# Mask bias on quarters of the array and products of zeros in the tail of a transformer-layer kernel

### What does this kernel compute?

```python
def _mha(q_in, k_in, v_in, ..., mask):
    q = (q_in @ qw + qb).reshape(b, sq, NHEAD, hd).transpose(0, 2, 1, 3)
    ...
    scores = jnp.einsum('bhqd,bhkd->bhqk', q, k) / jnp.sqrt(jnp.float32(hd))
    if mask is not None:
        scores = jnp.where(mask == 0, jnp.float32(-1000000000.0), scores)
    attn = jax.nn.softmax(scores, axis=-1)
    out = jnp.einsum('bhqk,bhkd->bhqd', attn, v)
    ...
x = _layernorm(tgt + _mha(tgt, tgt, tgt, ..., tgt_mask), g1, be1)
x = _layernorm(x + _mha(x, memory, memory, ..., None), g2, be2)
x = _layernorm(x + (jax.nn.relu(x @ w1 + b1) @ w2 + b2), g3, be3)
# linear attention
Q_phi, K_phi = jax.nn.elu(x), jax.nn.elu(key)
KV = jnp.einsum('bnd,bne->bde', K_phi, value)
Z = 1.0 / (jnp.einsum('bnd,bd->bn', Q_phi, K_phi.sum(axis=1)) + ATTN_EPS)
x = x + jnp.einsum('bnd,bde->bne', Q_phi, KV) * Z[..., None]
...                                   # the last layernorm
```

### What does the change do?

The identity product of 128 x 128 that opened each of the two banks becomes four products of 64 x 64 quarters, two to a bank. For the quarters off the diagonal the bias is kept a second time with its halves swapped, so the mask inputs, their int32 tiles and the bf16 biases double in size. In the last three iterations (i = 8, 9, 10) TensorE is given 69 products of zeros, 128 x 128 by 512 columns, at named places in the slots: the table's key is the slot counted from iteration 8 and the place in it.

```diff
@@ -138,10 +138,10 @@
         max_is_j = sb("max_is_j", [P, JJ])
         max_is_u = sb("max_is_u", [P, UNITS])
         unit_sel = sb("unit_sel", [P, UNITS, P], BF16)
-        mask_q_i = sb("mask_q_i", [P, S], I32)
-        mask_k_i = sb("mask_k_i", [P, S], I32)
-        bias_q = sb("bias_q", [P, S], BF16)
-        bias_k = sb("bias_k", [P, S], BF16)
+        mask_q_i = sb("mask_q_i", [P, RG, S], I32)
+        mask_k_i = sb("mask_k_i", [P, RG, S], I32)
+        bias_q = sb("bias_q", [P, RG, S], BF16)
+        bias_k = sb("bias_k", [P, RG, S], BF16)
         neg_half = sb("neg_half", [P, G])
         warm = sb("warm", [P, G])
         zeros_b = sb("zeros_b", [P, P], BF16)
@@ -373,15 +373,24 @@
 
         @block.tensor
         def _(pe):
-            def keep_busy(n):
+            def keep_busy(n, bank=s2_ps[0]):
 
                 for _ in range(n):
-                    nc.tensor.matmul(s2_ps[0][:, :], zeros_b[:], zeros_b[:].unsqueeze(1).to_broadcast([P, RH, S]),
+                    nc.tensor.matmul(bank[:, :], zeros_b[:], zeros_b[:].unsqueeze(1).to_broadcast([P, RH, S]),
                                      start=True, stop=True, skip_group_check=True)
 
             pe.wait_ge(M["blank_set"], 1)
             keep_busy(7)
             pe.wait_ge(M["w_first"], 16)
+
+            def add_bias(banks, bias):
+
+                for c in range(RG):
+                    for r in range(RG):
+                        rows = slice(RP * r, RP * (r + 1))
+                        nc.tensor.matmul(banks[r][RP * c:RP * (c + 1), :], id_b[rows, rows],
+                                         bias[rows, int(c != r), :].unsqueeze(1).to_broadcast([RP, RH, S]),
+                                         start=True, stop=False, skip_group_check=True)
 
             def query_major(kind, b, g, job, h):
 
@@ -392,9 +401,7 @@
                     wait_reuse(pe, M["maxt_ready"], job)
                 wait_reuse(pe, M["max_done"], job * UNITS + RG * h)
                 if kind == "s":
-                    for r in range(RG):
-                        nc.tensor.matmul(s1_ps[r][:, :], id_b[:], bias_q[:].unsqueeze(1).to_broadcast([P, RH, n]),
-                                         start=True, stop=False, skip_group_check=True)
+                    add_bias(s1_ps, bias_q)
                 for uu in range(2):
                     u = 2 * h + uu
                     for jj in range(JJ):
@@ -418,9 +425,7 @@
                 n = KLEN[kind]
                 wait_reuse(pe, M["exp_done"], job * UNITS + RG * h)
                 if kind == "s":
-                    for r in range(RG):
-                        nc.tensor.matmul(s2_ps[r][:, :], id_b[:], bias_k[:].unsqueeze(1).to_broadcast([P, RH, S]),
-                                         start=True, stop=False, skip_group_check=True)
+                    add_bias(s2_ps, bias_k)
                 for uu in range(2):
                     u = 2 * h + uu
                     for r in range(RG):
@@ -549,6 +554,20 @@
                     last = nc.tensor.matmul(bank[:, b * (D + 1):(b + 1) * (D + 1)], phi_q[:, b, :], kv_sb[:, b, :],
                                             start=True, stop=True)
                 last.then_inc(full("la"), 1)
+
+            TAIL_BLANKS = {(0, "y"): 3, (0, "pv"): 2, (0, "end"): 2,
+                           (1, "scores"): 8, (1, "y"): 3, (1, "pv"): 1, (1, "end"): 2,
+                           (3, "y"): 2, (3, "pv"): 2, (3, "att"): 1, (3, "proj"): 2, (3, "end"): 2,
+                           (4, "scores"): 2, (4, "y"): 2, (4, "pv"): 2, (4, "att"): 2, (4, "proj"): 2, (4, "end"): 3,
+                           (5, "scores"): 6, (5, "y"): 2, (5, "end"): 3,
+                           (6, "scores"): 2, (6, "y"): 4, (6, "pv"): 2, (6, "end"): 2,
+                           (7, "scores"): 5}
+
+            def blanks(i, k, at):
+
+                slot = 4 * (i - NG) + k
+                if (slot, at) in TAIL_BLANKS:
+                    keep_busy(TAIL_BLANKS[slot, at], (s2_ps if slot < 2 else s1_ps)[0])
 
             def light_work(i, k, u):
 
@@ -603,11 +622,14 @@
                         keep_busy(28)
                     if prev:
                         times_v(i, *prev, 1)
+                    blanks(i, k, "scores")
                     if nxt:
                         query_major(*nxt, 0)
                     if cur:
                         key_major(*cur, 0)
+                    blanks(i, k, "y")
                     light_work(i, k, 0)
+                    blanks(i, k, "pv")
                     if prev:
                         post_transpose_pv(*prev)
                     light_work(i, k, 1)
@@ -617,10 +639,12 @@
                         query_major(*nxt, 1)
                     if static(i) and i == NEXT and k == 3:
                         keep_busy(7)
+                    blanks(i, k, "att")
                     if prev:
                         post_transpose_att(*prev)
                     if cur:
                         key_major(*cur, 1)
+                    blanks(i, k, "proj")
                     if prev:
                         post_project(*prev)
                     light_work(i, k, 2)
@@ -630,6 +654,7 @@
                         transpose_max(nxt[3])
                     light_work(i, k, 3)
                     light_work(i, k, 4)
+                    blanks(i, k, "end")
 
             run_iterations(iteration)
 
@@ -1101,8 +1126,8 @@
         "x_t": x.reshape(b // G, G, s, d).transpose(0, 3, 1, 2),
         "ctx_n": c,
         "ctx_t": c.reshape(b // G, G, sk, d).transpose(0, 3, 1, 2),
-        "mask_q": mask,
-        "mask_k": mask.T,
+        "mask_q": np.stack([mask, np.roll(mask, s // RG, axis=0)], axis=1),
+        "mask_k": np.stack([mask.T, np.roll(mask.T, s // RG, axis=0)], axis=1),
         "weights": np.stack(blocks, axis=1),
         "cols": np.stack(columns, axis=1),
         "rows": np.stack(rows),
```

### What does the profiler show before the change?

How to read it: one execution, slowest core, us unless ns; L and a number is a source line. 1 busy time by engine, 2 the same in 40 slices (tenths; PEclk the granted TensorE clock), 3 DMA queues, 4 the chain that set the end, 5 groups by cost and what they waited for, 6 DMA issues and landing times.

```text
span 306.2 us, 7952 instructions
## 1 busy us (share of the span) xinstructions
PE 257.2 (84%) x2850; PEld 158.1 (52%) x2850; DVE 189.7 (62%) x601; ACT 152.9 (50%) x370; POOL 115.9 (38%) x226
## 2 busy tenths in 40 slices
PE   8869659889999999999999999999999884876830
PEld 4324325455565557655765576557555653743620
DVE  6055264777748884887488758875896545344131
ACT  3004424565757465746584657475755563363220
POOL 5020230123225372437343734382438155333635
PEclk9997997999999999999999999999999978695685
DMA  3390212121211122112211221112110001000000
GB/s 106 101 259 0 60 32 77 35 61 34 80 49 29 35 79 62 32 34 76 61 34 35 71 65 31 36 47 62 31 36 20 14 0 35 19 10 2 17 0 17
DMA packets 28622, 14.45 MB, mean 47 GB/s; under 512 B 8024, under 2 KB 28200, under 8 KB 28584
## 3 DMA queue, kind: packets, MB, share of 16 engines
q1 hardware_dynamic: 27576, 13.55, 15.8%
q10 hardware_dynamic: 1008, 0.40, 0.5%
HBM read 5.33 MB, written 1.05 MB: 21 GB/s over the span
## 4 chain that ended last, share of the span: by engine, by line
PE 61%; DVE 17%; SPq 6%; issue 5%; DMA 4%; POOL 3%; ACT 2%; POOLq 0%; DVEq 0%; ACTq 0%
PE proj_ps L486 10%; PE av_ps L456 9%; DVE neg_max L817 6%; SPq L295 6%; PE proj_ps L520 6%; PE s_ps L422 4%; PE s_ps L404 4%; PE s_ps L428 4%; PE post_ps L476 4%; PE s_ps L396 4%; PE s_ps L438 3%; PE post_ps L472 3%; DMA cq_wide<-cq_lo 2%; DMA w_sb<-in_weights 2%; DVE att L847 2%
## 5 line engine op out<-in xcount | busy, mean ns | idle before, releaser
L655 ACT ACTIVATE probs<-s_ps 128x512 f32<-128x512 f32 (+1 forms) x128 | 71.9, 592 | 62.1 <-PE s_ps L438 62.1
L817 DVE TENSOR_REDUCE neg_max<-s_ps 128x4 f32<-128x512 f32 (+1 forms) x128 | 68.5, 577 | 41.9 <-PE s_ps L404 41.9
L1017 POOL TENSOR_SCALAR var_e<-mv 128x1 f32<-128x1 f32 x32 | 7.1, 223 | 101.1 <-DVE mv L868 101.1
L396 PE MATMUL s_ps<-bias_q,id_b 128*128 128x512 bf16 x64 | 20.1, 396 | 9.4 <-DVE neg_max L817 4.1
L486 PE MATMUL proj_ps<-x_t,w_sb 128*128 128x256 f32 x80 | 25.8, 447 | 0.6 <-issue 0.6
L438 PE MATMUL s_ps<-max_x,unit_sel 64*128 64x256 bf16 (+1 forms) x256 | 25.2, 276 | 0.0
L661 ACT COPY av_sb<-av_ps 128x256 f32<-128x256 f32 x32 | 11.7, 364 | 24.4 <-PE av_ps L456 24.4
L833 DVE TENSOR_TENSOR max_x<-s_ps,max_is_j 128x256 bf16<-128x256 bf16 x32 | 13.6, 425 | 14.4 <-PE s_ps L413 14.4
L1026 POOL TENSOR_TENSOR y_g<-y_n,row_sb 128x128 f32<-128x128 f32 x32 | 14.5, 454 | 18.3 <-DVE y_n L874 18.3
L456 PE MATMUL av_ps<-probs,v_aug_c 77*32 77x128 f32 x512 | 21.1, 287 | 0.0
L456 PE MATMUL av_ps<-probs,v_aug_s 128*32 128x128 f32 x512 | 20.6, 279 | 0.2 <-ACT probs L655 0.2
(11 more groups left out here) (110 smaller groups left out, 505.4 us busy)
## 6 DMA issues: line engine op xcount, KB each, us to landing
xt_in<-in_x_t SPq DMA_DIRECT2D x8, 128.0 KB, 2.3
sq_wide<-sq_hi SPq DMA_DIRECT2D x32, 32.0 KB, 1.9
sq_wide<-sq_lo SPq DMA_DIRECT2D x32, 32.0 KB, 1.9
x_all<-in_x SPq DMA_DIRECT2D x8, 128.0 KB, 2.3
cq_wide<-cq_hi SPq DMA_DIRECT2D x32, 32.0 KB, 1.9
cq_wide<-cq_lo SPq DMA_DIRECT2D x32, 32.0 KB, 1.9
out<-o_all SPq DMA_DIRECT2D x8, 128.0 KB, 1.9
sk_rows<-sk_hi SPq DMA_DIRECT2D x14, 64.0 KB, 1.9
```

The costliest lines, as they stand in the source:

```text
L396: nc.tensor.matmul(s1_ps[r][:, :], id_b[:], bias_q[:].unsqueeze(1).to_broadcast([P, RH, n]), start=True, stop=False, skip_group_check=True)
L655: nc.scalar.activation(probs[0:n, h, r, :, :, :].rearrange("p u j n -> p (u j n)"), s2_ps[r][0:n, :], ACT.Exp, scale=SCALE).then_inc(M["ex ...
L817: nc.vector.tensor_reduce(neg_max[:, b, r, RH * h:RH * (h + 1)], scores, AX_X, ALU.max, negate=True).then_inc(M["max_done"], 1)
```

### What were the times without the change?

| what | value |
|---|---|
| median of 3 runs | 307.82 us (305.79 to 308.09) |
| the profiled execution | 308.05 us, span 306.2 us |
| busy: TensorE, VectorE, ScalarE, GpSimd | 257.2, 189.7, 152.9, 115.9 us |
| TensorE busy in 240:250, 250:260, 260:270 us | 8.06, 5.75, 9.01 us |
| TensorE busy in 270:280, 280:290, 290:300 us | 7.30, 6.71, 3.13 us |
| granted clock in these six stretches | 0.91, 0.84, 0.73, 0.78, 0.54, 0.80 |

### What was expected?

The prediction took a chain of waits not TensorE alone, though TensorE is busy over nine tenths of the steady part. It summed 307.8 - 6.7 (bias) - 3 (zeros) = 298 us and predicted 298.5 us, range 292 to 305.5.

### Did it help?

New time over old: 0.9675, so faster.

The changed kernel takes 298.22 us (median of 4 runs, 296.94 to 299.63) against 307.95 us for the kernel before in the same comparison: ratio 0.9675, 95% interval 0.9628 to 0.9721. The profiled execution took 296.94 us with a span of 295.0 us, 11.2 us less than the span before.

What follows compares the result with a forecast made beforehand.

Steps and rivals of the forecast that it cites:

- The price of a bias pair: Mask-bias identity products at L396 and L422: four overlapping quarters cut a pair from 0.54 to about 0.30 us, saving 0.24 us.
- four of the eight pairs: Steady iteration: two pairs at L396 and two at L422 are on the chain of waits, 0.54 to 0.60 us each.
- the other four: Steady iteration: the remaining identity pairs only lengthen the wait for the DMA, so quartering them saves nothing.
- the shadow of the DMA: Cross-attention query leg: four pairs run while queries are spread, ending with a 3.22 us transfer the next product awaits.
- How often: Steady part: four pairs on the chain in about seven full iterations, 28 x 0.24 = 6.7 us saved.
- The tail: Last iterations: 69 zero products, 14.7 us of work against some 12 us of idle, net 3 us saved.
- the low clock: Tail between 258 and 290 us: granted clock of 0.50 after idle stretches, an estimated 7 us lost.
- the zeros in the way: Tail: about 4 us of the zero products' work lands on the path.
- The way to the other side: Steady cross-attention DMA waits: clock falls, each iteration pays back over 1 us, zeros delay tail, 312 us; slower by over 1%: 0.09.

### Why was the prediction right, and where its steps were off?

**The main cause.** The kernel went from 307.95 to 298.22 us (ratio 0.9675) by two parts. The cheaper mask bias shortened a steady iteration from 30.27 to 29.39 us. The products of zeros held the granted clock of TensorE at 1.00 in the tail and shortened the tail from 65.0 to 60.8 us. (An iteration is taken here from one product KV of the linear attention, L528 before, to the next; the tail is taken from the sixth of them, at 241.19 us before and 234.20 us after, to the end.) With the quarters alone the iteration was 29.39 us and the tail 65.2; with the zeros alone 30.28 and 60.9. In these stretches the two parts add. The time of the whole kernel shows the quarters by themselves (ratio 0.9824, interval 0.9743 to 0.9906) but not the zeros by themselves (0.9935, interval 0.9868 to 1.0002). The forecast of 298.5 us named both mechanisms, but that it came within 0.3 us is in part luck: it put the bias too high (0.96 us an iteration for 0.88) and the zeros too low (3 us for 4.2), and the time up to the steady part scatters by more than either.

**The price of a bias pair.** The forecast took 0.54 us to become 0.30, a saving of 0.24 us. It became 0.34 us (0.60 became 0.41), a saving of 0.20. Pure streaming of four quarters side by side would take 0.21 us; some 0.13 us stay beside it, as 0.11 us did beside the 0.43 us of the two full products. The Trainium skill, TensorEngine Tiling (Array Packing), Key Properties, says that different tiles can run in parallel: the trace agrees, with 2,048 columns in 0.34 us. The Trainium skill says in the same section that a change of the tiling mode drains TensorE; whether the 0.13 us are that, no run here separates.

**Which pairs count.** The forecast said four of the eight pairs of an iteration are on the path and the other four worth nothing. With quarters for those four alone the iteration was 29.49 us, with quarters for the other four alone 30.18 us, against 30.28 with none: 0.79 us and 0.10 us. So a fifth pair counts, and it gives the 0.10 us (with quarters for it alone the iteration was 30.18 us too). The chain of the kernel before had it in three of its four steady iterations, directly behind the transpose of att, with 0.43 us; with quarters it took 0.34.

**Why the others do not count.** This step was wrong. The forecast said the four run in the shadow of the DMA that spreads the cross-attention queries, and it took that from a piece of 3.22 us in the chain. That piece stands in the chain of one steady iteration, the one it read. In the other three the same leg passes through VectorE, which works through its queue (two row maxima of 1.19 us together, statistics, the normalisation) before it delivers att. The two kinds of iteration took 30.32 us and 30.27 to 30.28 us. Three of the four pairs are ahead of att, and VectorE hides them: from the opening v-products to the transpose of att it was 4.55 us with full products and 4.56 us with quarters, and with quarters TensorE was idle for 0.47 us in front of it. The DMA lands nearly together with the end of that leg, so it might have hidden them too if VectorE had been faster; no run here separates that.

**How often.** The forecast read an iteration as 30.6 us, where the trace has 30.27, and multiplied 4 x 0.24 = 0.96 us by seven iterations, for 6.7 us. An iteration gave 0.88 us: four pairs at 0.20 and the fifth at 0.09. Five iterations gave 4.5 us, and the start up to the first product KV another 2.5 us in this pair of traces, 7.0 in all. The second number is not firm: eight kernels reached this product between 88.0 and 93.4 us, with and without quarters mixed. The clock fell in all of them somewhere between 20 and 72 us, but that does not order them: the changed kernel spent about 17 us there at 0.50 against about 7 us in the kernel before, estimates from 2 us stretches, and was the earlier of the two. What orders them is left open. In time the quarters alone gave 5.4 us of 308.

**The tail.** The forecast put 7 us on the low clock between 258 and 290 us, 4 us on the zeros in the way and 3 us net. Net it was 4.2 us (65.0 to 60.8), and 4.4 us beside the quarters (65.2 without zeros, 60.8 with them). The term that was mis-sized is the low clock. Each TensorE piece of the tail's chain at the low clock can be set against its time at 1.00 (3.75 us against 1.84 for eight records, 2.00 against 0.92 for four, 1.91 against 1.14 for the v-products, and so on). For the kernel before this gives about 6.7 us between 258 and 290 us, close to the 7, but 1.7 us more outside this window, 8.3 us in all; for the kernel with quarters and no zeros it gives about 8.9 us. The difference to the net, 4.1 and 4.5 us, is what the zeros take, an estimate that is near the 4 us of the forecast. That zeros do cost was shown by itself: with 38 of them in place of 69 the last product of the linear attention started 1.4 us earlier, counted from the last v-products ahead of them. The Trainium skill, TensorE: Matmul & The Clock Gate, Part 1, says that the throttled state is the default and that activity releases it. The traces agree: with zeros in the gaps the clock was 1.00 between 250 and 280 us, and with quarters and no zeros 0.50 to 0.73.

**The way to the other side.** The forecast named idle TensorE ahead of the DMA in the steady part, and a clock that falls there. In the changed kernel it did not happen. In one execution with quarters for only the four pairs that the forecast held worthless it did, once: TensorE was idle for 1.44 us ahead of the transfer, and that iteration took 33.2 us.

### What carries over to other kernels?

Small bias or selection products can be cut into quarters that run side by side, but count only those sets whose time no wait for another engine absorbs. Read the chain of several iterations before you count: here a large DMA piece stood in one of four, with nearly the same time as the others. A piece that ends within 0.2 us of another engine's work does not say which of the two is the limit; shorten one and look. In a tail full of short waits, products of zeros buy back the clock, and each one that lands in front of real work is paid for, so it pays to look for the fewest that hold the clock. Here 38 made the tail 0.9 us shorter than 69, but the time of the whole kernel (298.86 us against 298.22) does not show it.

### What did the runs show of the hardware that was not expected?

The clock fell behind pauses that passed without a fall elsewhere. In the kernel with quarters for only the four pairs that the forecast held worthless (its profiled execution, 307.0 us, was above the median of 305.44 us of its runs) the transfer of the queries landed late once, TensorE stood idle for 1.44 us, and the clock stayed at 0.50 for six microseconds:

```profile
229.53 0.31 PE L417 MATMUL s_ps<-ck_rows,cq_wide 64*128 64x77 bf16 x8 [1.44 <-DMA cq_wide<-cq_lo]
```

```profile
228.00:230.00 2.00, 0.56 (x13) 0.98 0.01 1
230.00:232.00 2.00, 2.00 (x12) 0.50 0.00 0
232.00:234.00 2.00, 1.70 (x14) 0.50 0.03 9
234.00:236.00 2.00, 2.00 (x13) 0.50 0.20 60
```

Yet with 38 zeros in the tail waits of 1.42 and 1.05 us passed at 1.00. The same two short waits (0.26 and 0.68 us, ahead of the first zeros) were followed by a fall in three of eight traces and by none in five: the kernel before, the one with quarters for those four pairs and the one with quarters for the fifth pair alone fell at 247 to 250 us, the others did not. Zeros behind that point cannot help there: with them the tail took 61.9 and 63.0 us in the last two of these three, for 60.8 us in the changed kernel. Such falls go with the scatter of the times: of the ten runs with the zeros and full identity products, the four under 307 us had a mean granted clock of 0.960 to 0.977, the six above 309 us one of 0.944 to 0.958. Why a given run falls and its twin does not is left open.
